# Expert weight copies shared between two engines, a closer order of the result gathers, and an earlier split of the second biases, in a graph attention and routed experts kernel

## The chip, the cores and the metric

The kernel runs on one core of a Trainium2 chip. The metric is the device time of one launch in microseconds (us); lower is better. Engines are named as the profile names them: PE (TensorE, matmuls), PEld (its weight loads), DVE (VectorE), ACT (ScalarE), POOL (GpSimd) and SP (SyncE, which only issues DMAs here).

## The reference, cut to what matters

```python
x = x + gnn(layernorm(x), adj, W, a_1, a_2, a_12, W_1, W_2)     # 16 graphs of 512 nodes, 128 features
x = x + ffn(layernorm(x), gate_w, gate_b, w1, b1, w2, b2, gamma, beta)

def ffn(x, ...):                                   # 8192 tokens, 16 experts, 2 of them per token
    gate_logits = x @ gate_w + gate_b
    topk_vals, topk_idx = top_k(gate_logits, 2)
    topk_w = softmax(topk_vals)
    h = relu(einsum('bsh,ehf->bsef', x, w1) + b1)              # H = 128, F = 256
    expert_out = einsum('bsef,efh->bseh', h, w2) + b2
    y = x + sum(topk_w * take(expert_out, topk_idx))
    return (y - mean(y)) / sqrt(var(y) + eps) * gamma + beta
```

gnn is dense attention over each graph's 512 nodes with a mask from adj, followed by an ELU. Everything is float32.

## The kernel before, in words

**Graph stage.** The function `turns` (three places on each engine) runs a software pipeline over the 16 graphs: turn k works on graph k (scores, mask, exponentials), on graph k-1 (attention values), on graph k-2 (ELU, second layer norm) and on graph k-3 (gate, top two experts, and the place of each token in a table ordered by expert). DVE's part of a turn is the function `body` at about line 1200: it ends, for what concerns us, with `mask(k + 1)` (L1089, tile no_edge), `slot(k - 3)` and `rows(k - 2)` (L1153, tile row_out). POOL scatters the 4 x 2 blocks of 128 normalised rows of graph k-4 into the table in DRAM, `expert_bins`, by indirect DMAs (`scatter_row`, L587). The order of instructions on each engine is written out by hand; engines wait for each other on semaphores.

**Second biases.** b2 (16 x 128) is cut into three bfloat16 parts whose sum is the float32 value. `bias_cut` on DVE (L1186 to L1194) has five small steps, each waiting for the one before. SP stores the parts to DRAM and loads them back in another layout, `b2_sum`, at graph numbers SPLIT_AT + 2 and SPLIT_AT + 3 of its own loop. Before, SPLIT_AT is 9, bias_cut is the first work of turn 9, and b2 itself is loaded at graph 4 of SP's loop. POOL clears b2_sum in turn 1. PE reads b2_sum only in the tile stage.

**Tile stage.** The table has NT = 158 real tiles of 128 tokens, each of one expert: 95 from graphs 0 to 9, then 63 from graphs 10 to 15. They go in batches of BT = 4. For a batch, SP loads the rows (`xg`), PE transposes them (L1006), ACT copies the transposes (`tokens_copy`, L780), DVE copies the tile's expert's first weights from w1_all to a ring w1_cur of WS = 12 places (`weights_copy`, L1351, 128 x 256 float32, SBUF to SBUF), PE multiplies (`first`, L1019), ACT adds the bias and applies the ReLU (`hidden_relu`, L789), PE adds b2_sum and multiplies by the second weights (`second`, L1032 and L1034), DVE scales and adds the token's row (`out_of`, L1382, tile y), and SP stores y to `expert_results` (L527). DVE issues the four weight copies of batch b+3 back to back ahead of out_of of batch b's first tile. PE's `first` waits on one semaphore for them, s_w1. There is one ring of w1_cur for all.

**Gathers.** POOL first finishes the scatters of the last graphs, then issues 16 x 8 = 128 indirect DMAs (`gather_results`, L640), in order: gather n of graph g brings, for 128 tokens, the result of one of their two experts into yy. Before gather n of graph g POOL waits until out_of has made `tiles_for_gather(g, n)` tiles:

```python
paced = last_tile(0) + 1 + (g * TPG * K + n) // BURST * (BURST + 1)
return min(max(last_tile(g) + 1, paced), NT)
```

last_tile(0) is 22, so with BURST = 4 each four gathers are held until five more tiles are made, and the last 20 gathers until all 158 are. Before the first gather of a graph POOL also waits until the results that the graph needs are stored.

**Final norm.** STATS gives for each graph the tile after whose out_of DVE adds up the two results of each token (`final_stats`, L1388, two operands in SBUF) and takes statistics: tile 46 + 10 g. It waits there for the graph's eight gathers, with out_of of the next tiles behind it. CENTRE, FINAL, ROOT and STORE follow it at fixed distances (1, 5, 7 and 28 tiles); ROOT is on ACT (L797), STORE on SP. What does not fit ahead of tile 158 is done behind the loop. The last graph is done in two halves (L1490 to L1505).

Of the kernel before, what the change touches and what calls it, by code (L numbers as in the profile page):

```python
# [19 lines left out]
def graph_attention_and_routed_experts(nc, x, adj, W, a_1, a_2, a_12, W_1, W_2, gate_w, gate_b, w1, b1, w2, b2,  # L20
                                       gamma, beta, out):
    G, N, D = x.shape
# [14 lines left out]
    BT = 4  # L37
    WS = 12
# [17 lines left out]
    VB = 4  # L56
    RB = 4
    PARTS = 3
    BURST = 4

    bins = [nc.dram_tensor(f"expert_bins_{u}", (sum(PLACES[:u + 1]) * P, ROW), F32, kind="Internal").ap()
            for u in range(2)]
# [4 lines left out]
    with ExitStack() as ctx:  # L67
# [3 lines left out]
        def sem(name):  # L71
            return ctx.enter_context(nc.semaphore(name))
# [137 lines left out]
        s_xg = [sem(f"tokens_loaded_{u}") for u in range(XS // BT)]  # L210
        s_tx, s_xgt = sem("xgT_done"), sem("xgT_copied")
        s_mm1, s_hr = sem("hidden_done"), sem("hidden_relu_made")
        s_w1 = sem("expert_w1_copied")
        s_mm2, s_y = sem("expert_out_done"), sem("expert_out_made")
        s_st = [sem(f"results_stored_{u}") for u in range(SG)]
        s_place = sem("places_made")
# [97 lines left out]

            return t if t < REAL[0] else t - REAL[0] + PLACES[0]

        STATS = {g: 46 + 10 * g for g in range(G - 2)}
        CENTRE = {g: n + 1 for g, n in STATS.items()}
        FINAL = {g: n + 5 for g, n in STATS.items()}
        ROOT = {g: n + 7 for g, n in STATS.items()}  # L320
# [41 lines left out]
        def batch(b):  # L362

            return range(BT * b, min(BT * b + BT, NT))
# [63 lines left out]
        def sums_of(g):  # L428

            return acc[:, g % AB, :]  # L430

        LATE = 5
        SPLIT_AT = 9
        CUTS = 5
        GATE_STEPS, SLOT_STEPS = 3, 6

# [8 lines left out]
        @block.sync  # L445
        def _(sp):
            x_v = x.rearrange("g (i p) d -> g p i d", p=P)
            adj_v = adj.rearrange("g (i p) j -> g p i j", p=P)
            def bcast(v, n):
                return v.rearrange("(a n) -> a n", a=1).to_broadcast((P, n))  # L450

            def load_x(g):
                sp.dma_start(xg_of(g), x_v[g]).then_inc(s_x[g % 3], 16)

            def load_adj(g):
                wait_for(sp, s_mask, g)
                sp.dma_start(adj_sb[:, :, :], adj_v[g]).then_inc(s_adj, 16)

            def blank(u, c):
                at = (c * CH + (PLACES[0] if u else 0)) * P  # L460
                sp.dma_start(bins[u][at:at + CH * P, :].rearrange("(p t) r -> p t r", p=P),
                             xg[:, 0:CH, :]).then_inc(s_blank_bins[u][c], 16)

            load_x(0)
            sp.dma_start(a2_sb[:, :], a_2).then_inc(s_first_w, 16)
            sp.dma_start(a1_sb[:, :], a_1).then_inc(s_first_w, 16)
            load_adj(0)
            load_x(1)
            sp.dma_start(gate_sb[:, :], gate_w).then_inc(s_gate_w, 16)
            sp.dma_start(gate_bias[:, :], bcast(gate_b, E)).then_inc(s_gate_w, 16)  # L470
            load_x(2)
            sp.wait_ge(s_blank, 1)
            blank(0, 0)
            sp.dma_start(results[REAL[0] * P:PLACES[0] * P, :], xg[:, 0, 0:D]).then_inc(s_blank_results, 16)
            for g in range(1, G):
                load_adj(g)
                if g in (1, 3, 5, 7, 9):
                    blank(0, (g + 1) // 2)
                if g in (10, 11, 13, 15):
                    blank(1, (g - 9) // 2 if g > 10 else 0)  # L480
                if g + 2 < G:
                    load_x(g + 2)
                if g == 2:
                    sp.dma_start(b1_rows[:, :], b1.rearrange("e (c p) -> (e c) p", p=P)).then_inc(s_late, 16)
                    sp.dma_start(gamma_all[:, :], bcast(gamma, D)).then_inc(s_late, 16)
                    sp.dma_start(beta_all[:, :], bcast(beta, D)).then_inc(s_late, 16)
                if g == 4:
                    sp.dma_start(w2_sb[:, :].rearrange("p (a d) -> p a d", d=D),
                                 w2.rearrange("e (c p) d -> p (e c) d", p=P)).then_inc(s_late, 16)
                if g == 4:  # L490
                    sp.dma_start(b2_rows[:, :], b2).then_inc(s_b2, 16)
                if g == 6:
                    sp.dma_start(w1_all[:, :, :], w1.rearrange("e p f -> p e f")).then_inc(s_late, 16)
                if g == SPLIT_AT + 2:
                    sp.wait_ge(s_cut, CUTS)
                    sp.dma_start(bias_parts.rearrange("j e d -> e j d"), b2_part[:, :, :]).then_inc(s_parts, 16)
                if g == SPLIT_AT + 3:
                    sp.wait_ge(s_parts, 16)
                    sp.wait_ge(s_cleared, 1)
                    for j in range(PARTS):  # L500
                        sp.dma_start(b2_sum[32 * j:32 * j + 1, :],
                                     bias_parts[j:j + 1].rearrange("j e d -> j (e d)")).then_inc(s_b2_sum, 16)

            out_v = out.rearrange("g (i p) d -> g p i d", p=P)

            def store(g):
                sp.wait_ge(s_fo, g + 1)
                sp.dma_start(out_v[g], xg_of(g)).then_inc(s_out, 16)

            def load_tokens(b):  # L510
                for r in loads(b):
                    u = 0 if r[0] < REAL[0] else 1
                    if r[0] in (0, REAL[0]):
                        for g in range(GROUPS[u][1] - RB, GROUPS[u][1]):
                            bin_wait(sp, g)
                    wait_for(sp, s_y, r[-1] - XS + 1)
                    v = r[0] % XS
                    sp.dma_start(xg[:, v:v + len(r), :],
                                 bins[u][pos(r[0]) * P:(pos(r[-1]) + 1) * P, :].rearrange("(t p) r -> p t r", p=P)).then_inc(
                        s_xg[r[0] // BT % (XS // BT)], 16)  # L520

            def store_results(t):
                r = stored_as(t)
                if r:
                    sp.wait_ge(s_y, r[-1] + 1)
                    v = y_slot(t)
                    sp.dma_start(results[pos(t) * P:(pos(r[-1]) + 1) * P, :].rearrange("(t p) d -> p t d", p=P),  # L527
                                 y[:, v:v + len(r), :]).then_inc(s_st[group_of(t) % SG], 16)

            for n in range(NT + SD):  # L530
                if n < NT and n % BT == 0:
                    load_tokens(n // BT)
                if n >= SD:
                    store_results(n - SD)
                if graph_at(n, STORE) is not None:
                    store(graph_at(n, STORE))
            for g in range(begun(STORE, NT + SD), G - 1):
                store(g)
            for h in range(2):
                sp.wait_ge(s_half_out, h + 1)  # L540
                sp.dma_start(out_v[G - 1][:, 2 * h:2 * h + 2, :],
                             xg_of(G - 1)[:, 2 * h:2 * h + 2, :]).then_inc(s_out, 16)
            sp.wait_ge(s_out, 16 * (G + 1))
# [105 lines left out]
        def _(act):  # L649
# [133 lines left out]
            def hidden_relu(p):  # L783
# [8 lines left out]
                for t in (2 * p, 2 * p + 1):  # L792
                    experts.ahead(pos(t))

            def final_root_of(g):
                act.wait_ge(s_fvar, g + 1)
                nc.scalar.activation(final_root[:, g % VB, :], final_var[:, g % VB, :], ACT.Sqrt).then_inc(s_root, 1)  # L797
# [19 lines left out]
            for b in range(1, BATCHES):  # L817
                for p in pairs(b):
                    hidden_relu(p)
                if b + 2 < BATCHES:  # L820
                    tokens_copy(b + 2)
                if b == 1:
                    rows_copy(g - 1)
                if b == 2:
                    gate_weights(g - 1)
                    rows_out(g - 1)
                if b == 3:
                    rows_copy(g)
                if b == 4:
                    gate_weights(g)  # L830
                    rows_out(g)
                    act.preload_act_table(ACT.Sqrt)
                for t in batch(b):
                    if graph_at(t, ROOT) is not None:
                        final_root_of(graph_at(t, ROOT))
# [5 lines left out]
        def _(pe):  # L841
# [167 lines left out]
            def first(b):  # L1009

                pe.wait_ge(s_xgt, b + 1)
                for p in pairs(b):
                    if p < 4:
                        pe.wait_ge(*graph_reads[hidden_bank(p)])
                    wait_for(pe, s_hr, p - 3)
                    pe.wait_ge(s_w1, 2 * p + 2)
                    for t in (2 * p, 2 * p + 1):
                        for c in range(FC):
                            m1 = mm(hidden_of(t, c), w1_cur[:, t % WS, c * P:(c + 1) * P], xgT[:, t % NB, :], start=True,  # L1019
# [59 lines left out]
        def _(dve):  # L1079
# [98 lines left out]
            def first_stats(g):  # L1178
                dve.wait_ge(s_x[g % 3], 16 * (g // 3 + 1))
                stats(g, 0, s_bn1, s_mv1)  # L1180
# [16 lines left out]
            def body(k, b, h):  # L1197
# [6 lines left out]
                if k == -1:  # L1204
# [1 line left out]
                    mask(0)  # L1206
                    feature_shift(1)
                    return
                if k == SPLIT_AT:
                    bias_cut()  # L1210
                if has(k, 0):
                    scores(k, 0)
                if has(k, 2):
# [2 lines left out]
                    scores(k, 1)  # L1216
                if has(k, -2):
                    first_stats(k + 2)
                if k == GROUPS[0][1] + 3:
                    tile_table(0)  # L1220
                if has(k, 3):
# [131 lines left out]
            def weights_copies(b):  # L1353

                for t in batch(b):
                    weights_copy(t)
                    experts.ahead(pos(t))

            experts = TileNumbers(dve, expert_i, E - 1)
# [189 lines left out]
```

## Time and profile before

| what | us |
|---|---|
| timed runs, median of 3 | 490.79 (488.13 to 491.48) |
| the profiled execution, its own time | 489.58 |
| its span, from the first to the last instruction | 487.8 |
| PE busy | 424.2 |
| DVE busy | 389.5 |
| POOL busy | 332.3 |
| ACT busy | 319.2 |

The rows further down come from that one profiled execution. Their times are us from the start of the span; a duration in a summary over many instructions is in us where it is a total and in ns where it is a mean. "Idle before" is the time for which the engine did nothing ahead of an instruction, and what stands behind "<-" is what ended it; "issue" means nothing that the profile shows.

### The profile page before, as it was taken

The numbers are of one execution on the slowest core, as the hardware profiler recorded it, in microseconds if no ns is written. First come the engines' busy times: TensorE is split into PE (matmuls) and PEld (weight loads), VectorE is DVE, ScalarE is ACT, GpSimd is POOL, SyncE is SP. The second block draws the span as 40 slices with busy tenths as digits, with TensorE's granted clock in tenths as the row PEclk, the third lists the DMA queues.
The fourth block names the chain that finished last, engine by engine and source line by source line (L and its number), as shares of the span: only waits on it lengthen the run. The fifth ranks groups of instructions, "written<-read, shape, count | busy, mean of one in ns | idle before, by whom it ended". The sixth has DMA issues, their size and how long they took to land.

```text
span 487.8 us, 11586 instructions
## 1 busy us (share of the span) xinstructions
PE 424.2 (87%) x3215; PEld 366.1 (75%) x3215; DVE 389.5 (80%) x1800; ACT 319.2 (65%) x859; POOL 332.3 (68%) x336
## 2 busy tenths in 40 slices
PE   6899999999989999989989899999999999991000
PEld 5477777787767877767778799999999999991000
DVE  5546799999899999998778777689988879797544
ACT  3688988888978889877746476656566556460000
POOL 2412157888777888866585768778778777777772
PEclk9999999999999999999989899999999999996555
DMA  8635864754653537328111455657767777655222
GB/s 252 208 122 194 261 227 161 242 190 142 233 205 114 196 124 234 131 86 273 39 41 33 121 157 148 174 140 203 194 189 192 201 198 187 162 147 138 73 71 65
DMA packets 82275, 78.84 MB, mean 162 GB/s; under 512 B 7795, under 2 KB 67619, under 8 KB 80934
## 3 DMA queue, kind: packets, MB, share of 16 engines
q1 hardware_dynamic: 73446, 60.99, 41.6%
q0 software_dynamic: 8192, 16.86, 12.0%
q8 instruction: 28, 0.46, 0.4%
q10 hardware_dynamic: 576, 0.26, 0.2%
q14 instruction: 33, 0.27, 0.2%
HBM read 44.44 MB, written 33.65 MB: 160 GB/s over the span
## 4 chain that ended last, share of the span: by engine, by line
DVE 40%; PE 40%; issue 9%; POOL 6%; ACT 3%; DMA 1%; DVEq 1%; POOLq 0%; SPq 0%
PE bank L1034 15%; PE bank L1019 13%; POOL yy L640 6%; DVE bn L1095 5%; DVE prob L1111 4%; DVE no_edge L1089 3%; PE bank L1006 3%; DVE row_out L1153 3%; DVE z L1124 2%; DVE x_sb L1136 2%; DVE mv L1100 2%; DVE top_no L1265 2%; DVE x_sb L1132 2%; PE bank L1032 2%; DVE top L1260 1%
## 5 line engine op out<-in xcount | busy, mean ns | idle before, releaser
L587 POOL DMA_INDIRECT expert_bins<-row_out,slots x128 | 141.7, 1107 | 39.7 <-issue 32.5
L640 POOL DMA_INDIRECT yy<-expert_results,slots x128 | 137.7, 1076 | 39.0 <-issue 32.9
L789 ACT ACTIVATE hidT<-bank,b_cols 128x128 f32<-128x128 f32 x316 | 86.8, 383 | 54.2 <-PE bank L1019 48.3
L1034 PE MATMUL bank<-w_sb,hidT 128*128 x632 | 93.9, 291 | 0.0
L1034 PEld LDWEIGHTS bank<-w_sb,hidT 128*128 128x128 f32 x632 | 84.7, 195 | 2.0
L1019 PE MATMUL bank<-xgT,w_cur 128*128 128x128 f32 x632 | 79.1, 279 | 0.0
L1019 PEld LDWEIGHTS bank<-xgT,w_cur 128*128 128x128 f32 x632 | 75.2, 195 | 0.2
L886 PEld LDWEIGHTS bank<-vh,probT 128*128 128x128 f32 x512 | 63.2, 192 | 15.0 <-issue 13.9
L886 PE MATMUL bank<-vh,probT 128*128 128x128 f32 x512 | 65.5, 276 | 0.7 <-ACT probT L672 0.7
L1382 DVE SCALAR_TENSOR_TENSOR y<-bank,xg 128x128 f32<-128x128 f32 x158 | 47.1, 343 | 23.5 <-PE bank L1034 22.7
L878 PE MATMUL bank<-featT,qT 128*128 128x512 f32 x128 | 65.3, 592 | 0.0
L681 ACT ACTIVATE prob<-prob,row_min 128x512 f32<-128x512 f32 x64 | 46.1, 720 | 22.2 <-DVE row_min L1111 22.0
L1111 DVE CUSTOM_DVE_ANT_0 prob<-bank,relu 128x512 f32<-128x512 f32 x64 | 42.6, 680 | 17.4 <-ACT relu L677 17.3
L573 POOL TENSOR_SCALAR var_eps<-mv 128x4 f32<-128x4 f32 x32 | 9.4, 292 | 64.9 <-DVE mv L1100 64.6
L578 POOL TENSOR_TENSOR rstd<-var_eps,half 128x4 f32<-128x4 f32 x32 | 48.3, 1509 | 2.7
L797 ACT ACTIVATE final_root<-final_var 128x4 f32<-128x4 f32 x16 | 3.5, 219 | 58.6 <-DVE final_var L1403 58.6
L677 ACT ACTIVATE relu<-bank 128x512 f32<-128x512 f32 x64 | 37.7, 591 | 5.4 <-PE bank L878 3.3
L672 ACT COPY probT<-bank 128x512 f32<-128x512 f32 x64 | 35.9, 586 | 5.0 <-PE bank L868 5.0
L1351 DVE COPY w_cur<-w_all 128x256 f32 x158 | 36.2, 290 | 2.0 <-issue 1.6
L868 PEld LDWEIGHTS bank<-ident,prob 128*128 128x128 f32 x256 | 30.5, 145 | 9.1 <-issue 7.6
L868 PE MATMUL bank<-ident,prob 128*128 128x128 f32 x256 | 36.4, 274 | 0.1
L1032 PE MATMUL bank<-b_sum,ones_bf 96*128 x158 | 35.4, 224 | 0.0
(145 smaller groups left out, 763.2 us busy)
## 6 DMA issues: line engine op xcount, KB each, us to landing
adj_sb<-in_adj_dram SPq DMA_DIRECT2D x16, 1024.0 KB, 6.3
expert_bins<-xg SPq DMA_DIRECT2D x10, 1032.0 KB, 9.8
expert_results<-y SPq DMA_DIRECT2D x78, 128.0 KB
xg<-expert_bins SPq DMA_DIRECT2D x38, 258.0 KB, 3.9
x_sb<-in_x_dram SPq DMA_DIRECT2D x16, 256.0 KB
out_dram<-x_sb SPq DMA_DIRECT2D x15, 256.0 KB
expert_bins<-row_out,slots POOLq DMA_INDIRECT x128
w_all<-in_L_ffn_w_dram SPq DMA_DIRECT2D x1, 2048.0 KB, 13.6
```

Source lines behind the costliest of these rows:

```text
L578: nc.gpsimd.tensor_tensor(rstd[:, o:o + TPG], var_eps[:, o:o + TPG], half[:, o:o + TPG], ALU.pow).then_inc(done, 1)
L587: nc.gpsimd.indirect_dma_start(bins[u], bass.IndirectOffsetOnAxis(ap=slots[:, g, i, j:j + 1], axis=0), row_out[:, r, j, i, :], None).then_ ...
L640: nc.gpsimd.indirect_dma_start(yy[:, b, i, j * D:(j + 1) * D], None, results[0:rows, :], bass.IndirectOffsetOnAxis(ap=slots[:, g, i, j:j + 1],
L681: nc.scalar.activation(prob[:, i, :], prob[:, i, :], ACT.Exp, bias=row_min[:, i:i + 1], scale=-1.0, accum_out=tile_at(row_sum, k, i)).then ...
L789: r = nc.scalar.activation(hidT[:, t % NB, c * P:(c + 1) * P], hidden_of(t, c), ACT.Relu, bias=b1_cols[:, bass.ds(e * FC + c, 1)])
L868: last = nc.tensor.transpose(bank[2 + i % 2][:, c * P:(c + 1) * P], prob[:, i, c * P:(c + 1) * P], ident[:, :])
L878: mm(bank[i % 2][:, :], qT[:, b, i * P:(i + 1) * P], featT[:, b, :], start=False, stop=True).then_inc(s_s, 1)
L886: last = mm(bank[6][:, i * P:(i + 1) * P], probT[:, i, c * P:(c + 1) * P], vh[:, b, c, 0:D], start=(c == 0), stop=(c == TPG - 1))
L1019: m1 = mm(hidden_of(t, c), w1_cur[:, t % WS, c * P:(c + 1) * P], xgT[:, t % NB, :], start=True, stop=True)
L1034: m2 = mm(out_psum(t), hidT[:, t % NB, c * P:(c + 1) * P], w2_sb[:, bass.ds((e * FC + c) * D, D)], start=False, stop=(c == FC - 1))
L1111: V.tensor_tensor_reduce(prob[:, i, :], bank[i % 2][:, :], relu4[:, i % 2, :], -ALPHA, 3e38, ALU.add, ALU.min, row_min[:, i:i + 1]).then_i ...
L1382: V.scalar_tensor_tensor(out=y[:, y_slot(t), :], in0=out_psum(t), scalar=xg[:, v, D:D + 1], in1=xg[:, v, 0:D], op0=ALU.mult, op1=ALU.add). ...
```

## The change

The constant BURST goes from 4 to 8: eight gathers are held until nine more tiles are made. STATS goes from every tenth to every ninth tile. From tile 12 on the first weights of even tiles are copied by ACT, two tiles of each batch, right behind tokens_copy of the same batch; DVE keeps tiles 0 to 11 and the odd ones. PE waits on a semaphore of each. b2 is loaded at the start of SP's queue, behind the load of graph 2; SPLIT_AT is 0, and bias_cut stands behind first_stats in turn 0.

```diff
-    BURST = 4
+    BURST = 8
...
-        s_w1 = sem("expert_w1_copied")
+        s_w1, s_w1_late = sem("expert_w1_copied"), sem("expert_w1_copied_late")
...
-        STATS = {g: 46 + 10 * g for g in range(G - 2)}
+        STATS = {g: 46 + 9 * g for g in range(G - 2)}
...
+        FIRST_COPIES = 3 * BT
+
+        def copied_by_dve(n):
+
+            return min(n, FIRST_COPIES) + max(0, n - FIRST_COPIES) // 2
+
         LATE = 5
-        SPLIT_AT = 9
+        SPLIT_AT = 0
...
             load_x(2)
+            sp.dma_start(b2_rows[:, :], b2).then_inc(s_b2, 16)
             sp.wait_ge(s_blank, 1)
...
-                if g == 4:
-                    sp.dma_start(b2_rows[:, :], b2).then_inc(s_b2, 16)
...
+            def weights_copies(b):
+                for t in batch(b)[::2]:
+                    e = experts.of(pos(t))
+                    act.wait_ge(s_mm1, (t - WS) // 2 + 1)
+                    nc.scalar.copy(w1_cur[:, t % WS, :],
+                                   w1_all[:, bass.ds(e, 1), :].rearrange("p a f -> p (a f)")).then_inc(s_w1_late, 1)
...
                 if b + 2 < BATCHES:
                     tokens_copy(b + 2)
+                    weights_copies(b + 2)
...
-                    pe.wait_ge(s_w1, 2 * p + 2)
+                    pe.wait_ge(s_w1, copied_by_dve(2 * p + 2))
+                    wait_for(pe, s_w1_late, 2 * p + 2 - copied_by_dve(2 * p + 2))
...
-                if k == SPLIT_AT:
-                    bias_cut()
                 if has(k, 0):
                     scores(k, 0)
...
                 if has(k, -2):
                     first_stats(k + 2)
+                if k == SPLIT_AT:
+                    bias_cut()
...
                 for t in batch(b):
-                    weights_copy(t)
+                    if t < FIRST_COPIES or t % 2:
+                        weights_copy(t)
                     experts.ahead(pos(t))
```

## Rows read from the trace of the kernel before

**Rows 1.** Busy time in three stretches; columns PE, PEld, DVE, ACT, POOL, clock, DMA, GB/s

```profile
243.90:303.10 59.20, 54.41 (x474) 51.94 (x473) 45.13 (x223) 34.87 (x107) 43.44 (x40) 0.94 0.37 101
303.10:440.50 137.40, 137.40 (x1233) 135.81 (x1232) 117.61 (x494) 82.27 (x284) 107.56 (x98) 1.00 0.68 179
440.50:487.80 47.30, 0.49 (x4) 0.30 (x3) 25.73 (x116) 1.03 (x5) 30.09 (x30) 0.53 0.31 85
```

**Rows 2.** The chain that ended last, its last transfer

```profile
478.53 2.51 DMA yy<-expert_results,slots
```

**Rows 3.** The gathers, line 640: the page's group, and the line's durations

```profile
L640 POOL DMA_INDIRECT yy<-expert_results,slots x128 | 137.7, 1076 | 39.0 <-issue 32.9
...
L640 POOL DMA_INDIRECT yy<-expert_results,slots x128: 940/947/1871, 303.1 to 478.5; - x128
```

**Rows 4.** Who waited for whom: total us, times, longest

```profile
POOL yy L640 <- DVE y L1382: 6.1, 20, 0.3
```

**Rows 5.** Timeline, DVE and POOL: tile 20 made, tiles 142 and 143, gather 96

```profile
294.35 0.61 DVE L1382 SCALAR_TENSOR_TENSOR y<-bank,xg 128x128 f32<-128x128 f32 x2 [0.59 <-PE bank L1034]
...
431.51 0.60 DVE L1382 SCALAR_TENSOR_TENSOR y<-bank,xg 128x128 f32<-128x128 f32 x2
...
437.92 0.94 POOL L640 DMA_INDIRECT yy<-expert_results,slots  x1 [0.30 <-issue]
```

**Rows 6.** Timeline: gathers, each with what DVE ran across it

```profile
310.07 0.89 DVE L1351 COPY w_cur<-w_all 128x256 f32 x4
...
310.16 1.61 POOL L640 DMA_INDIRECT yy<-expert_results,slots  x1 [0.31 <-issue]
...
342.05 1.44 POOL L640 DMA_INDIRECT yy<-expert_results,slots  x1 [0.30 <-issue]
...
342.49 0.89 DVE L1351 COPY w_cur<-w_all 128x256 f32 x4
...
432.03 0.48 DVE L1351 COPY w_cur<-w_all 128x256 f32 x2
...
432.19 1.14 POOL L640 DMA_INDIRECT yy<-expert_results,slots  x1 [0.30 <-DVE y L1382]
...
459.49 0.69 DVE L1388 TENSOR_TENSOR acc<-yy 128x512 f32<-128x512 f32 x1 [4.50 <-DMA yy<-expert_results,slots]
459.60 1.39 POOL L640 DMA_INDIRECT yy<-expert_results,slots  x1 [0.30 <-issue]
```

**Rows 7.** Chain that ended last, masks of turns 8, 9, 10

```profile
136.16 1.14 DVE no_edge L1089
...
152.22 1.14 DVE no_edge L1089
...
166.85 1.14 DVE no_edge L1089
```

**Rows 8.** Timeline, DVE: the first step of bias_cut in turn 9

```profile
140.69 0.23 DVE L1186 CAST b_part<-b_rows 16x128 bf16<-16x128 f32 x1
```

**Rows 9.** Timeline, DVE, turn 0: end of the statistics, third scores

```profile
19.41 0.38 DVE L1100 BATCH_NORM_AGGREGATE mv<-bn 128x2 f32<-128x6 f32 x4
21.06 0.69 DVE L1111 CUSTOM_DVE_ANT_0 prob<-bank,relu 128x512 f32<-128x512 f32 x1 [1.27 <-ACT relu L677]
```

**Rows 10.** DMA issues: the load of b2; its last number is us to landing

```profile
b_rows<-in_L_ffn_b_dram SPq DMA_DIRECT2D x1, 8.0 KB, 12.4
```

**Rows 11.** Timeline, start of the tile stage: DVE's copies of batch 4, PE's wait

```profile
270.62 0.89 DVE L1351 COPY w_cur<-w_all 128x256 f32 x4
...
274.62 0.63 PE L917 MATMUL bank<-ident,row_out 128*128 128x128 f32 x4 [1.94 <-DVE slots L1322]
```

**Rows 12.** Timeline, POOL: first scatter of the last graph

```profile
289.90 0.96 POOL L587 DMA_INDIRECT expert_bins<-row_out,slots  x1 [1.62 <-DVE slots L1322]
```

**Rows 13.** Timeline, ACT: a copy from SBUF, and the wait of a usual batch

```profile
284.38 0.61 ACT L715 COPY row_out<-row_out 128x512 f32<-128x512 f32 x1
...
304.36 2.17 ACT L789 ACTIVATE hidT<-bank,b_cols 128x128 f32<-128x128 f32 x8 [1.80 <-PE bank L1019]
```

## The prediction

> **What bounds the kernel now.** I first read the table of busy time by stretches [rows 1]. It shows three regimes: the start of the tile stage (243.9 to 303.1), its steady part (303.1 to 440.5), where PE is busy for all of 137.40 us, and an end of 47.30 us in which PE is done and POOL and DVE alone work. The chain that ended last shows what that end is: a row of gathers, the last begun at 478.53 [rows 2], its transfer of 2.51 us and then some 7 us of DVE to the span's end at 487.8. So PE bounds the middle, but the end is set by when POOL has issued gather 128. A microsecond taken from POOL's line is a microsecond of the kernel; one taken from PE in the steady part is nothing, as long as the line is later.
>
> Is POOL's line held by its own speed or by the pacing? The 128 gathers begin at 303.1 and run to 478.5, 1.38 us apart on average, while the median one is 0.947 us and the least 0.940 [rows 3]. With the constant gap of 0.30 that is 1.25 us, which is the floor. The idle time, 39.0 us, is 128 such gaps; a wait that tiles ended never exceeds 0.3 us [rows 4], which is that gap too. The pacing agrees: tiles are made 137.16 us / 122 = 1.124 us apart [rows 5], five tiles per four gathers are 1.405 us per gather. That is about POOL's pitch, and it invites the reading that the pacing holds it. But gather 96 needs tile 142, made by 432.1, and begins at 437.92 [rows 5]: POOL is late by 5.8 us. It is behind all along, since its first gather waits for the scatters. POOL runs at its own speed, which is slower than the floor.
>
> What slows it: busy time is 137.7 [rows 3], 128 x 0.94 would be 120.3, so 17.4 us are stretch. Gathers laid over DVE's instructions show the pattern [rows 6]. Four weight copies run from 310.07 to 310.96; the gather begun at 310.16 ends at 311.77, 0.81 after them. The gather begun at 342.05 meets its four near its end: they end at 343.38, it ends at 343.49, 0.11 later. A group of only two copies (432.03 to 432.51) gives a gather ending at 433.33, 0.82 after. POOL stands until the group of copies is over. The sum over both operands in SBUF (L1388) does the same at 459.49: ends 460.18, gather ends 460.99. Sorting all 128 gathers like this, 39 touch copies and hold 12.7 us of the stretch, L1388 and L1490 hold some 2.9, the rest 1.6.
>
> The Trainium skill, SBUF: State Buffer, section "Who interferes with whom", says that such a copy on DVE takes a port pair shared with GpSimd for the whole instruction, that ACT waits for nobody, and that issue order decides who blocks. By that rule copies on ACT cost the gathers nothing. The trace agrees on DVE's side (above); no ACT copy of these weights is in it.
>
> **The change part by part.**
>
> *Copies on ACT: the gathers.* DVE's group per batch falls from four copies (0.89 us) to two (0.48) [rows 6]. How much stretch goes? A gather is hit when one of its two sensitive moments falls in the group, so the chance goes with the group's length, and the wait, the rest of the group, does too: the stretch goes with the square, (0.48/0.89)^2 = 0.29. Were it proportional only, 0.54. Of the 12.7 us about 0.8 is the small noise that all gathers have (39 x 0.02), which leaves 11.9. The square saves 8.4, the proportional rule 5.5; all of it would be 11.9, and nothing if the two copies hit as hard as four. I take 8.4: the hits in the steady part come at drifting phases, and around 310 the old groups locked onto each third gather (each stretched by 0.67), which a shorter group cannot do, since three gathers and one short wait are less than the 4.46 us of a batch.
>
> *The same for the last scatters.* From 289.90 [rows 12] to the first gather at 303.1 [rows 3] POOL issues eight scatters in 13.2 us where 8 x 1.25 = 10.0 is the floor. Of the 3.2 I take 1.4 as saved; a part is other work of DVE. Ends: 0 and 2.5.
>
> *Copies on DVE at the start.* The copies of batch 4 (0.89 at 270.62) stand ahead of the places of graph 14, for which PE then waits 1.94 us [rows 11]. Half of them off that path is 0.41 to 0.45. Against it, ACT's new copies of batch 3 stand ahead of its copy of transposed rows for the next gate. I take 0.3, ends -0.5 and 0.5 (up to 2 more if PE's shorter rest kept its clock, 0.94 in that stretch [rows 1]).
>
> *The cost on ACT.* The nearest row is a copy of 128 x 512 from SBUF, 0.61 us [rows 13]; one of half the columns is below that and above 0.22, DVE's. Two per batch are 0.45 to 1.22. ACT waits 1.80 us per usual batch for PE [rows 13], and its busy share is 82.27/137.40 = 60% [rows 1]. So the copies are hidden, and PE has its weights over a batch early: DVE's group comes three batches ahead, ACT's two. If that cover were gone, each microsecond of excess would come 33 times. Queued behind them on ACT are the ReLUs of the next batch and ROOT; PE needs those ReLUs one step later. The new wait of PE has nothing to wait for.
>
> The Trainium skill, VectorE: DVE Perf Modes, section on the TRN2 errata, prices a ScalarE copy from SBUF at 224 cycles plus its columns, at 1.2 GHz: an estimate of 0.40 us for 256 columns against DVE's 0.22, so the move costs more engine time than it frees. By it two copies would be 0.80 per batch, and the sum would stay as it is.
>
> *BURST 8.* The last 20 gathers were held until tile 158; now only the last 8 are, and eight gathers are allowed per nine tiles, 10.1 us, 1.26 per gather. Since the pacing releases nobody now, a looser one gives 0 by itself. It matters as permission: with the stretch gone POOL would need (134.84 - 8.4)/96 = 1.32 per gather, where 134.84 is 437.92 - 303.08, and the old pacing of 1.405 would have held it after some 70 gathers. Then about 5 us of the gain would have been lost. The new one does not bind. Nor do the stores: gather 80 needs tile 117 stored; by the pitch above that tile is made near 402, and POOL comes there at 300 + 80 x 1.32 = 405.6, which leaves 3.6 us for the store.
>
> *STATS every ninth tile.* DVE does the same 16 final norms, 13 instead of 12 ahead of tile 158, in time freed from the copies (its busy share was 117.61/137.40 = 86% [rows 1]). Its waits are the danger: graph 12's last gather is number 103; from a start near 300 it begins at 300 + 103 x 1.32 = 436 and lands 2.5 later [rows 2], 438.5; tile 154 is made near 293 + 134 x 1.124 = 443.6. Slack 5 us, no wait. Value 0.
>
> *Biases.* Masks of turns 9 and 10 were 16.06 apart, those of 10 and 11 14.63 [rows 7]; turn 9's bias_cut begins at 140.69 [rows 8] on DVE, which is the chain there. So turn 9 loses 1.43. In turn 0 DVE ends its statistics at 19.8 and waits 1.27 for ACT until 21.06 [rows 9]. A cut of about 1.35 fits that gap within 0.1. b2 must be there: issued near 5.0, behind SP's first eight issues, it took 12.4 to land in its old place [rows 10], hence 17.4. On SP one issue of about 0.5 us goes ahead of the first blank store, which nothing waits for; the stores and loads of the parts, at graphs 2 and 3, stand behind the loads of the masks, and the next mask is 12 us away. Value 1.4, ends 0.5 and 1.5. It shifts everything after it.
>
> **The sum.** 8.4 + 1.4 + 0.3 + 1.4 = 11.5, with 0 for pacing, STATS and ACT. The profiled execution's own time was 489.58 (1.78 around its span), so 478.1; the median of the runs is 490.79, 1.2 above it: forecast 479.3. The end after the last gather (9.3 us) stays.
>
> **The rivals.**
>
> *A. The collisions shrink less.* Two copies hit nearly as often since POOL's phase adapts, or L1388 and the others take their place. For it: POOL's waits are whole, up to the group's end; against: the row with two copies, stretched by 0.20 only. Gathers give 3 to 6 instead of 8.4: 482 to 485, say 483.
>
> *B. Nothing on the gathers.* The stretch belongs to something else that goes with the batch. Against: the ends at +0.81 and +0.11 repeat. Only 3.1 remains: 487.7.
>
> *C. The pacing was the bound* and the stretched gathers were hidden waits for tiles. Then all 128 run at the floor: last gather at 300 + 127 x 1.25 = 458.8 instead of 478.5, time 471. For: equal pitches of 1.38 and 1.405. Against: the lateness of 5.8.
>
> *D. Slower: ACT becomes the bound of the tile stage.* Place: ReLUs late behind the copies, PE waits in `second`. Price 33 x (2c - 1.8) for a copy of c us. The gathers of the last graph wait for tile 158 near 446 but come at 458 in the forecast, so 12 us of lateness cost nothing, and another 11.5 eat the gain: it decides from c = 1.25, twice the nearest row. At c = 1.35 the time is about 494.
>
> **Chances.** Forecast 0.62, A 0.20, B 0.09, C 0.05, D 0.04. The range 474.5 to 485.5 takes the forecast's ends (gathers near 11.9, scatters at 2.5 below; gathers near 3 above) and A; B, C and D, 0.18, stay out. A measurement tells about 1% here, 4.9 us: faster means under 485.9. The forecast, A and C give 0.87 faster, B 0.09 the same, D 0.04 slower.
>
> **What would show it.** Gathers in the tile stage about 1.32 apart instead of 1.40, their busy sum near 129 instead of 137.7; least duration still 0.94; a gather that meets two copies still ends 0.81 or 0.11 after them; last gather near 467, and more than 20 gathers left when PE is done, not 8; masks of turns 9 and 10 14.6 apart, turn 0 no longer than before; ACT's wait per batch 1.0 instead of 1.8, PE still at 100% of the stage. It is wrong if gathers stay 1.40 apart, if DVE waits long at L1388 ahead of tile 158, or if PE idles after 300.

## The result, and the profile after

Before: 489.96 us, the median of 10 runs (486.53 to 493.0). Changed: 474.93 us, the median of 10 (474.02 to 478.76). The ratio is 0.9704, interval 0.9671 to 0.9736. The forecast was 479.3, range 474.5 to 485.5: the time lies inside, near the low end, and 15.0 us went where 11.5 were forecast. The profiled execution took 474.76, its span is 473.0, so against the profiled one of before 14.8 us are to be placed.

The page of the changed kernel, with the gather group (columns as in rows 3; the line is now 645):

```profile
span 473.0 us, 11677 instructions
...
L645 POOL DMA_INDIRECT yy<-expert_results,slots x128 | 128.7, 1005 | 39.0 <-issue 31.1
```

And what the trace has of this source line (shortest, median and longest in ns, begin and end of the whole):

```profile
L645 POOL DMA_INDIRECT yy<-expert_results,slots x128: 940/944/1457, 297.4 to 463.8; - x128
```

The shortest gather and the gaps are those of before [rows 3]; only the stretch is less, 128.7 of busy time instead of 137.7. That is 9.0 us. The line also begins earlier: 297.35 instead of 303.08. Its head and tail in the timeline of POOL, first the first scatter of the last graph (before: 289.90 [rows 12]), then the first and the last gather:

```profile
286.03 0.96 POOL L592 DMA_INDIRECT expert_bins<-row_out,slots  x1 [1.39 <-DVE slots L1336]
...
297.35 1.25 POOL L645 DMA_INDIRECT yy<-expert_results,slots  x1 [0.31 <-issue]
...
463.80 0.94 POOL L645 DMA_INDIRECT yy<-expert_results,slots  x1 [0.30 <-issue]
```

From the last gather to the span's end it is 9.2 us (before 9.3), so the whole gain lies ahead of 463.80. The masks for turns 9, 10 and 11, made in turns 8, 9 and 10 as in rows 7, in the chain that ended last:

```profile
135.59 1.14 DVE no_edge L1103
150.59 1.14 DVE no_edge L1103
165.22 1.14 DVE no_edge L1103
```

The last of these stood at 166.85 [rows 7]. So, in four stretches: up to that mask 1.6 us; from there to the first scatter of the last graph 123.05 before and 120.81 after, 2.2; the eight scatters 13.18 and 11.32, 1.9; the gathers' line, 175.45 and 166.45, 9.0. With 0.1 at the end that is 14.8.

The second of these is at the start of the tile stage. The timeline of DVE and PE there, where before PE rested 1.94 us [rows 11]:

```profile
268.00 0.55 DVE L1365 COPY w_cur<-w_all 128x256 f32 x2
...
271.65 0.63 PE L930 MATMUL bank<-ident,row_out 128*128 128x128 f32 x4 [1.50 <-DVE slots L1336]
...
274.02 0.66 PE L1048 MATMUL bank<-w_sb,hidT 128*128 x4
```

The busy times of five microseconds about it, in the changed kernel and then in the one before (columns as in rows 1; the granted clock is the last but two):

```profile
272.00:277.00 5.00, 4.30 (x37) 3.93 (x36) 1.93 (x10) 0.80 (x2) 3.78 (x5) 1.00 0.39 109
```

```profile
275.00:280.00 5.00, 5.00 (x32) 4.68 (x30) 1.63 (x7) 0.59 (x1) 3.78 (x5) 0.66 0.30 95
```

The rest is 1.50, and behind it the granted clock stays at 1.00, the upper of the two levels (2.4 GHz); four matmuls of the second weights take 0.66. Before, the mean was 0.66, a stretch partly at the lower level (1.2 GHz), and three such groups took 1.17 each.

How much of the 2.2 us is this? From the end of PE's rest to the first scatter of the last graph it is 15.28 us before (274.62 to 289.90) and 14.38 in the changed kernel (271.65 to 286.03): 0.9. The rest itself is 0.4 shorter. The remaining 0.9 stands ahead of the rest, where ACT waits for the first batch's hidden values. The kernel before, the changed kernel, and a second profile of the changed kernel (after_again, below):

```profile
252.83 2.18 ACT L789 ACTIVATE hidT<-bank,b_cols 128x128 f32<-128x128 f32 x8 [5.15 <-PE bank L1019]
```

```profile
250.31 2.17 ACT L794 ACTIVATE hidT<-bank,b_cols 128x128 f32<-128x128 f32 x8 [4.24 <-PE bank L1033]
```

```profile
251.75 2.18 ACT L794 ACTIVATE hidT<-bank,b_cols 128x128 f32<-128x128 f32 x8 [5.15 <-PE bank L1033]
```

PE multiplies by the first weights there, at a mean granted clock of 0.56, 0.63 and 0.55 in the three profiles; the sixteen matmuls take 3.49, 3.10 and 3.50. The second profile of the same kernel does not have this 0.9, so it can't be put down to the change.

The turn where the biases are cut now, DVE's timeline: the last step of the cut and the third scores, which stood at 21.06 behind a wait of 1.27 [rows 9]:

```profile
20.66 0.21 DVE L1208 CAST b_part<-b_rest 16x128 bf16<-16x128 f32 x1
20.91 0.69 DVE L1125 CUSTOM_DVE_ANT_0 prob<-bank,relu 128x512 f32<-128x512 f32 x1
```

And ACT in a usual batch of the changed kernel, where it waited 1.80 [rows 13]:

```profile
316.63 0.78 ACT L804 COPY w_cur<-w_all 128x256 f32 x2
...
318.62 2.17 ACT L794 ACTIVATE hidT<-bank,b_cols 128x128 f32<-128x128 f32 x8 [1.20 <-PE bank L1033]
```

Two copies take 0.78: the second begins 0.31 after the first, and each lasts 0.47. The Trainium skill's figure for a ScalarE copy from SBUF (VectorE: DVE Perf Modes, the section on the TRN2 errata) gave an estimate of 0.80 for two: for the pair this trace agrees; a single copy at 0.47 is longer than the 0.40 of that estimate.

### The profile page after: what moved, and what is told of

Same layout as the page of the kernel before. It is cut to its first block, busy times and chain, and to the rows that moved or that the text cites. A ratio compares the mean times of both kernels' runs of the same rounds, so it can differ in the third digit from the quotient of the medians.

```text
span 473.0 us, 11677 instructions
## 1 busy us (share of the span) xinstructions
PE 422.9 (89%) x3215; PEld 364.9 (77%) x3215; DVE 375.0 (79%) x1727; ACT 340.2 (72%) x932; POOL 321.5 (68%) x336
## 4 chain that ended last, share of the span: by engine, by line
PE 41%; DVE 40%; issue 9%; POOL 5%; ACT 3%; DVEq 1%; DMA 1%; ACTq 0%; POOLq 0%
PE bank L1048 15%; PE bank L1033 14%; DVE bn L1109 5%; DVE prob L1125 4%; POOL yy L645 4%; DVE no_edge L1103 3%; PE bank L1019 3%; DVE row_out L1167 3%; DVE z L1138 2%; DVE x_sb L1150 2%; DVE mv L1114 2%; DVE top_no L1279 2%; DVE x_sb L1146 2%; PE bank L1046 2%; DVE top L1274 1%
## 5 line engine op out<-in xcount | busy, mean ns | idle before, releaser
L592 POOL DMA_INDIRECT expert_bins<-row_out,slots x128 | 139.4, 1089 | 39.1 <-issue 32.8
L645 POOL DMA_INDIRECT yy<-expert_results,slots x128 | 128.7, 1005 | 39.0 <-issue 31.1
L1048 PE MATMUL bank<-w_sb,hidT 128*128 x632 | 92.5, 288 | 0.0
L1048 PEld LDWEIGHTS bank<-w_sb,hidT 128*128 128x128 f32 x632 | 83.4, 192 | 1.9
L899 PEld LDWEIGHTS bank<-vh,probT 128*128 128x128 f32 x512 | 63.3, 192 | 14.1 <-issue 13.9
L921 PE MATMUL bank<-W,featT 128*128 128x256 f32 x128 | 30.3, 379 | 0.0
## 6 DMA issues: line engine op xcount, KB each, us to landing
expert_results<-y SPq DMA_DIRECT2D x78, 128.0 KB
```

The costliest lines, as they stand in the source:

```text
L592: nc.gpsimd.indirect_dma_start(bins[u], bass.IndirectOffsetOnAxis(ap=slots[:, g, i, j:j + 1], axis=0), row_out[:, r, j, i, :], None).then_ ...
L645: nc.gpsimd.indirect_dma_start(yy[:, b, i, j * D:(j + 1) * D], None, results[0:rows, :], bass.IndirectOffsetOnAxis(ap=slots[:, g, i, j:j + 1],
L899: last = mm(bank[6][:, i * P:(i + 1) * P], probT[:, i, c * P:(c + 1) * P], vh[:, b, c, 0:D], start=(c == 0), stop=(c == TPG - 1))
L1048: m2 = mm(out_psum(t), hidT[:, t % NB, c * P:(c + 1) * P], w2_sb[:, bass.ds((e * FC + c) * D, D)], start=False, stop=(c == FC - 1))
```

## The experiments

All ratios are to the kernel before, on the same chip, with their intervals. Three chips were used, on which the kernel before took 489.1 us (act_only, burst4, no_act, split_only), 487.2 (double_copy, double_memset, start_on_dve, stats10) and 489.0 (after_again, stats10_again, three_on_act, four_on_act). Times in us are comparable only within such a group.

### Which part carries the gain

**act_only.** The changed kernel with BURST 4, STATS every tenth tile and the biases as before.

```diff
-    BURST = 8
+    BURST = 4
-        STATS = {g: 46 + 9 * g for g in range(G - 2)}
+        STATS = {g: 46 + 10 * g for g in range(G - 2)}
-        SPLIT_AT = 0
+        SPLIT_AT = 9
```

> Theory (nearly all of the gain is the copies on ACT: shorter groups on DVE stretch the gathers less, the last scatters less, and PE keeps its clock at the start of the tile stage): 9.0 + 1.9 + 2.3 of the 14.8 us stay, so about 476.5 to 478, ratio about 0.973. The pacing of 4 per 5 tiles holds the gathers back a little in the middle, but the 20 that it leaves behind tile 158 at 1.25 us each end where the free line ended. Rival (BURST 8 and STATS 9 carry much of it): over 482.

Measured: 483.3 us, ratio 0.9891 (0.9852 to 0.9930). The theory missed and the rival's number came (over 482): the copies alone bring about a third. Their effect on the start is there (PE's rest 1.51, no slow group behind it, first gather at 299.0). But the gathers' line took 172.7 us, not 166.5: its busy sum is 131.0, 2.3 more than in the changed kernel, and its idle time 42.9 instead of 39.0, held by the pacing at gathers 56, 60, 72, 76, 88 and 92.

**burst4.** Only BURST goes back.

```diff
-    BURST = 8
+    BURST = 4
```

> The prediction said that the old pacing would hold the freed line and cost about 5 us of the gain: 480. What the trace of after now says: gather 108, the first of the last 20, was issued at 439.94 there, about when tile 158 is made, so holding it until then costs under 1.5 us: 475 to 476.5.

Measured: 483.0 us, ratio 0.9879 (0.9842 to 0.9916), that is 8 us slower than the changed kernel. The expectation was wrong, and the text on record ahead of the result was nearer: it said 5 us. The gathers' line, its waits by this kernel's trace, and two places where it stood:

```profile
L645 POOL DMA_INDIRECT yy<-expert_results,slots x128: 938/945/1458, 298.5 to 472.4; - x128
...
  DVE y L1397: 14.7, 29
```

```profile
436.19 0.94 POOL L645 DMA_INDIRECT yy<-expert_results,slots  x1 [1.20 <-DVE y L1397]
...
447.22 0.94 POOL L645 DMA_INDIRECT yy<-expert_results,slots  x1 [1.35 <-DVE y L1397]
```

In the kernel before no such wait was longer than the constant gap of 0.3 [rows 4]; here several are. The last row is gather 108. The changed kernel issued it at 439.94, here it waited for tile 158 and went at 447.22: 7.3 us, of which 1.2 come from ahead of the line. Each hold is small, but the line has no slack to make it up, since behind a hold each gather costs its 1.25 us. My expectation asked only about the last release, but the holds begin at gather 56, and at gather 92 the line was already 5.7 us behind the changed kernel's (425.0 against 419.3). It also took tile 158 for made at about 440: here it was made at 446.95, 5.4 later than in the changed kernel, since the held gathers keep DVE waiting at the norm of graph 12, with the last tiles behind it:

```profile
442.92 0.69 DVE L1403 TENSOR_TENSOR acc<-yy 128x512 f32<-128x512 f32 x1 [3.34 <-DMA yy<-expert_results,slots]
```

This second wait is not what the 8 us hang on: in act_only, with norms every tenth tile, tile 158 was made at 442.2, and gather 108 still came only at 446.84.

**no_act.** The other side: BURST 8, STATS 9 and the early split, all copies on DVE.

```diff
-        FIRST_COPIES = 3 * BT
+        FIRST_COPIES = NT
```

(ACT's loop then copies nothing.)

> Theory: gathers stay 1.40 us apart, PE's clock falls at the start of the tile stage as before, only the 1.6 us of the earlier bias split stay: about 488.5, ratio 0.997. DVE now waits at L1388 for gathers from graph 7 on, up to some 4 us at graph 12, which POOL's line covers. Rival (BURST 8 releases the gathers by itself): under 480. Rival (those waits reach PE and cost): over 492.

Measured: 486.5 us, ratio 0.9953 (0.9931 to 0.9975), with the expected 0.997 inside. The loose pacing and the closer norms without the copies bring nothing that can be told from the early split alone (next run). Gathers 138.2 us busy, from 299.56 to 475.51. One thing was not expected: the eight last scatters took 11.8 us (287.75 to 299.56) where they take 13.2 before, though all copies are on DVE. In split_only and double_copy they take 13.2. DVE does wait for gathers at the norms. Who waited for whom in the steady part, then three of those waits in DVE's timeline:

```profile
DVE acc L1403 <- DMA yy<-expert_results,slots: 11.3, 6, 3.7
...
PE bank L1046 <- DVE y L1397: 2.5, 4, 1.4
```

```profile
404.08 0.69 DVE L1403 TENSOR_TENSOR acc<-yy 128x512 f32<-128x512 f32 x1 [2.91 <-DMA yy<-expert_results,slots]
...
416.08 0.69 DVE L1403 TENSOR_TENSOR acc<-yy 128x512 f32<-128x512 f32 x1 [2.83 <-DMA yy<-expert_results,slots]
...
426.89 0.69 DVE L1403 TENSOR_TENSOR acc<-yy 128x512 f32<-128x512 f32 x1 [0.69 <-DMA yy<-expert_results,slots]
```

They reach PE, and the last tile is made at 451.1 instead of 441.6. Even so the end does not move, as POOL's line is later.

**split_only.** The kernel before with the early load of b2 and the split in turn 0 (the changed kernel with BURST 4, STATS 10, FIRST_COPIES = NT).

> Theory: turn 9 is shorter by 1.4 us, turn 0 no longer, and everything behind shifts: ratio 0.9965 to 0.9970, about 1.5 us. Rival (the shift is taken up by a wait further on, since POOL or PE is late at the start of the tile stage): 1.000.

Measured: 487.3 us, ratio 0.9965 (0.9939 to 0.9992): as expected. In the chain that ended last its masks stand at 135.51, 150.50 and 165.13, the last 1.7 earlier than before [rows 7].

### Is it that POOL stands while DVE copies?

**double_copy.** The changed kernel; DVE makes each of its copies twice, first into a spare tile. ACT keeps its half.

```diff
+                if t >= FIRST_COPIES:
+                    wait_for(dve, s_spare, spares[0] - 3)
+                    V.tensor_copy(spare[:, spares[0] % 4, :], w1_all[:, bass.ds(e, 1), :].rearrange("p a f -> p (a f)")).then_inc(s_spare, 1)
+                    spares[0] += 1
                 V.tensor_copy(w1_cur[:, t % WS, :], w1_all[:, bass.ds(e, 1), :].rearrange("p a f -> p (a f)")).then_inc(s_w1, 1)
```

> The changed kernel, with a second copy of the same weights into a spare tile ahead of each of DVE's two copies of a batch: ACT keeps its half, DVE's groups are four copies long again. Theory (a gather stands while such a group runs, so the stretch goes with the group's length, and more than linearly): stretch back to some 15 to 17 us, gathers 1.40 apart in the tile stage, time 483 to 486. Rival (the gain came with the copies' work leaving DVE's way, not with POOL standing): whatever DVE's load costs shows in the memset twin too, and the two are alike.

Measured: 486.0 us, ratio 0.9957 (0.9936 to 0.9977). In us this is the upper end of what the theory gives, but this chip is the faster one: the ratio is above that of the range (486 of 490 is 0.992). Nearly the whole gain is gone, since the start of the tile stage and the scatters went back too, which the expectation had left out.

**double_memset.** The twin: the spare tile is cleared instead.

```diff
-                    V.tensor_copy(spare[:, spares[0] % 4, :], w1_all[:, bass.ds(e, 1), :].rearrange("p a f -> p (a f)")).then_inc(s_spare, 1)
+                    V.memset(spare[:, spares[0] % 4, :], 0.0).then_inc(s_spare, 1)
```

> The twin: instead of the second copy DVE clears a spare tile of the same size, which is as much DVE time or more and reads nothing. Theory: gathers are not stretched by it, busy sum stays within 2 us of 128.7, time 475 to 477. Rival (DVE's load as such): 483 to 486 like the twin.

Measured: 477.8 us, ratio 0.9812 (0.9777 to 0.9846). The gather line of double_copy, then that of double_memset:

```profile
L647 POOL DMA_INDIRECT yy<-expert_results,slots x128 | 136.5, 1066 | 39.0 <-issue 31.4
```

```profile
L647 POOL DMA_INDIRECT yy<-expert_results,slots x128 | 128.0, 1000 | 39.0 <-issue 29.3
```

The two differ only in what DVE does for some 0.27 us per tile (a memset 0.27, a copy 0.29). Copies put 8 us of stretch back into the gathers, memsets put back none. Both begin the line near 301, where stats10 on the same chip begins it at 298.3: the longer groups on DVE bring back PE's longer rest with slow groups behind it (next run), and the eight scatters take 12.9 us in the twin instead of 11.3. So the twin is 0.8 us above the expectation, and 1.8 above stats10. The pair separates copies from DVE's load for the gathers alone.

The Trainium skill (SBUF — State Buffer, "Who interferes with whom") says that a DVE copy in a 2-port mode holds a port pair shared with GpSimd for the whole instruction, and that the other engine blocks meanwhile; here the pair of runs agrees, 136.5 against 128.0.

### The start of the tile stage

**start_on_dve.** The changed kernel, with all copies of batches 3 to 5 on DVE.

```diff
-        FIRST_COPIES = 3 * BT
+        FIRST_COPIES = 6 * BT
-                for t in batch(b)[::2]:
+                for t in (t for t in batch(b) if t >= FIRST_COPIES and t % 2 == 0):
```

> The changed kernel, with all copies of batches 3, 4 and 5 on DVE as before. Theory: PE's rest ahead of the last graph's transposes is 1.94 us again instead of 1.50, the matmuls behind it run at the lower clock again, and the first gather comes 2 to 2.5 us later: 477 to 477.5, ratio to before 0.975. Rival (the clock there falls or not by chance): 475 to 475.5.

Measured: 475.8 us, ratio 0.9751 (0.9724 to 0.9779). The ratio is what was expected, but the times do not show a loss: the interval overlaps that of the changed kernel (0.9671 to 0.9736, on another chip), and on its own chip start_on_dve is as fast as stats10 below (476.0), which keeps the copies on ACT. What can be read is the trace. PE behind its rest:

```profile
273.70 0.63 PE L930 MATMUL bank<-ident,row_out 128*128 128x128 f32 x4 [1.86 <-DVE slots L1336]
...
274.98 1.17 PE L1048 MATMUL bank<-w_sb,hidT 128*128 x4
276.04 1.17 PE L1048 MATMUL bank<-w_sb,hidT 128*128 x4
277.11 1.17 PE L1048 MATMUL bank<-w_sb,hidT 128*128 x4
```

The slow groups are back. All fourteen profiles fall in line: where the rest is 1.86 to 2.15 (before, no_act, split_only, double_copy, double_memset, start_on_dve) two or three groups take over 1 us; where it is 1.05 to 1.51 (the other eight) none does. From the rest's end to the first scatter it takes 15.1 to 16.4 us in the six and 14.4 in all the eight. So in the profiled executions it isn't chance, and the slow groups cost 0.8 to 0.9 us (2.0 in split_only), beside the 0.4 of the rest. Whether every unprofiled execution has them, no trace shows: the profiled one of start_on_dve is the slowest of its six (477.6, the fastest 474.5).

### What is left

**stats10.** The changed kernel with norms every tenth tile.

```diff
-        STATS = {g: 46 + 9 * g for g in range(G - 2)}
+        STATS = {g: 46 + 10 * g for g in range(G - 2)}
```

> The changed kernel with final norms after every tenth tile again. Theory: POOL's line sets the end, so nothing changes: 474.5 to 475.5. One DVE wait of 3.3 us at a final norm ahead of tile 158 goes. Rival (the closer norms are what keeps the end short): over 477.

Measured: 476.0 us, ratio 0.9766 (0.9739 to 0.9792), which looked like a loss of 0.6% against a ratio from another chip. It was run again beside the changed kernel.

**after_again** and **stats10_again**, on one chip:

> The changed kernel itself, beside the next three on one chip, so that differences of 1 us can be read. Expected ratio to before 0.970 to 0.973. Its trace should show the same three signs as the first one: PE's rest of 1.50, no slow matmuls behind it, gather busy sum near 128.7.

> The changed kernel with norms after every tenth tile, on the same chip as the changed kernel. Theory (POOL's line sets the end, the norms' place is free): within 0.5 us of it. Rival (the place of the norms is worth what the last call seemed to show, 0.6%): 2 to 3 us slower.

Measured: 475.6 us, ratio 0.9716 (0.9677 to 0.9756), a gain of 13.4 us, and 475.9 us, ratio 0.9732 (0.9695 to 0.9769). The place of the norms is worth nothing that these times can tell, 0.3 us between medians. PE's rest, the fast groups behind it and the busy sum (128.1) repeat in the first. One thing does differ: gather 80 (see below) stands for 1.49 and 2.87 us in the two profiles with norms every tenth tile, and for 0.30 and 0.65 in the two with every ninth.

**three_on_act** and **four_on_act**: three, or all four, of a batch's copies on ACT from tile 12 on.

```diff
+        def on_act(t):
+
+            return t >= FIRST_COPIES and t % 4 in (0, 1, 2)
...
-                for t in batch(b)[::2]:
+                for t in (t for t in batch(b) if on_act(t)):
...
-                    if t < FIRST_COPIES or t % 2:
+                    if not on_act(t):
```

> Three of each batch's four copies on ACT, one on DVE, from tile 12 on. Theory: DVE's group is 0.29 us, the stretch by copies nearly goes, gathers' busy sum about 126.5 instead of 128.7, 2 us faster than the changed kernel. ACT's third copy of 0.37 us fits in the 1.0 us that it still waits per usual batch. Rival (ACT becomes late): PE idles in the tile stage, but POOL's line covers up to 10 us of that, so at worst no change.

> All four copies of a batch on ACT from tile 12 on. ACT then has 2.8 + 4 x 0.37 = 4.3 us per batch of 4.46, plus roots and register loads, so it is at its limit and PE should be late by some us at tile 158, behind POOL's cover of about 10. Theory: gathers' busy sum near 126, 2 to 3 us faster than the changed kernel. Rival (ACT sets the pace of the tiles, gathers wait for tiles): no faster, or slower, with POOL waits of over 1 us for y.

Measured: 475.3 us, ratio 0.9724 (0.9686 to 0.9763), and 475.8 us, ratio 0.9736 (0.9695 to 0.9777): no faster than the changed kernel. The stretch at copies did fall, from 4.1 us to 1.8 and 0. The whole busy sum is 126.1 and 127.1, which is hardly below the 126.5 to 128.7 of the four profiles with two copies on ACT: with four on ACT the gathers that meet DVE's other work over two operands in SBUF hold 6.6 us instead of 4.1. ACT did keep up: PE is busy 139.41 of the 139.60 us of the steady part with three, 140.79 of 141.20 with four. What took most of the rest is one place in POOL's line, gather 80; first in three_on_act, then in four_on_act, then in the changed kernel:

```profile
404.05 0.98 POOL L649 DMA_INDIRECT yy<-expert_results,slots  x1 [2.05 <-issue]
```

```profile
403.29 0.94 POOL L649 DMA_INDIRECT yy<-expert_results,slots  x1 [2.71 <-DMA expert_results<-y]
```

```profile
403.61 0.94 POOL L645 DMA_INDIRECT yy<-expert_results,slots  x1 [0.30 <-DMA expert_results<-y]
```

Gather 80 is the first of graph 10, the first whose tiles are in the second group. With BURST 8 it needs 118 tiles made and their results stored. The faster lines come there too early and stand for 2.05 and 2.71 us (of the first the profile names no cause). In this profile the changed kernel arrives just when the store has landed; in after_again it stands there for 0.65. So it sits at the corner of two bounds; no version here beats it.

## Why the prediction was right or wrong

The forecast time came out, and so did its largest term, with its mechanism. Of the smaller terms one was mis-sized, and one is in part luck.

**Gathers: right, 8.4 forecast, 9.0 measured.** Sorting each profile's gathers by what DVE ran across them, those that touch copies hold 12.7 us of stretch before, 4.1 in the changed kernel, 1.8 with three copies on ACT and 13.6 in double_copy. Groups are 0.89, 0.48, 0.28 and again four copies long. Less the 0.8 of small noise, the first three are 11.9, 3.3 and 1.0: 1, 0.28 and 0.08, where the squares of the lengths are 1, 0.29 and 0.10. The other profiles repeat this: 12.9 and 14.1 us at copies with four on DVE (no_act, split_only), 3.6 to 4.7 with two. Rival A, a lesser shrinking, and rival B, none, fall here. So does C: with BURST 8 and all copies on DVE the gathers stay at 138.2.

**Scatters: 1.4 forecast, 1.9 measured, in part luck.** With groups of two copies they take 11.3 us in all seven profiles. With four they take 13.2 in three, but 11.8 in no_act: there the groups fall otherwise on the scatters. So between 0.5 and 1.9 belongs to the shorter groups.

**Biases: right, 1.4 forecast, 1.6 measured** up to the mask at 165.22, 1.7 in split_only. The part of bias_cut's old place is 1.4: the two turns that end at 136.16 and 152.22 took 31.0 together, and 29.6 after (120.96 to 150.59), the same in all twelve kernels that cut in turn 0. The masks that I had expected 14.6 apart are 15.0 apart (135.59 to 150.59); the turn ahead of them gave the other part. Two small things I had not forecast repeat in the twelve: the second mask comes 0.3 to 0.4 sooner behind the first (10.6 to 10.7 instead of 11.0), and the turns up to the mask at 120.96 take 0.3 more; no run settles why. What is over 1.5 is a shift of the whole trace, as the first mask begins anywhere from 11.98 to 13.77.

**The start of the tile stage: mis-sized, and it is the step that failed.** I took 0.3 for half of batch 4's copies off the path, and wrote "up to 2 more if PE's shorter rest kept its clock" as an end of the range, left out of the sum. That end is what came: PE's rest fell from 1.94 to 1.50, the clock stayed up, three groups at 1.17 became 0.66 each. The stretch measured 2.2, of which 1.3 is this (0.4 of rest, 0.9 behind it) and repeats in after_again; the other 0.9 lies ahead of the rest and does not. start_on_dve brings the slow groups back. The rows for it were at hand: the slow groups stood directly behind the rest. With 1.3 in place of 0.3 the sum is 12.5, of 14.8; what is left is about 0.6 at the gathers, 0.5 at the scatters, 0.2 at the biases and that 0.9.

**BURST 8: right as "0 by itself", and as permission mis-sized.** no_act against split_only shows the 0; burst4 shows the permission, 8 us, where I wrote 5. I had placed the hold after some 70 gathers and at 1.405 apart; it begins at gather 56, comes in steps of four gathers, and in burst4 the tiles themselves are late at the norms. The slack at gather 80 was mis-sized too: I had left 3.6 us for the store, and the changed kernel has none.

**STATS: right within what can be measured,** 0. **ACT: right,** the copies are covered, though ACT's wait per batch is 1.20 and not 1.0; rival D needed copies of 1.25 us, they last 0.47. (Its price for 1.35 was mis-added: 33 x 0.9 less 12 is 17.7, so 497 and not 494.) Of the other signs, the gathers of the tile stage are 1.32 apart as forecast, and the last gather came at 463.8 instead of near 467.

## What to carry to other kernels

An indirect gather issued by POOL costs its engine 1.25 us here, and more while DVE copies from SBUF to SBUF; lay DVE's long copies on ACT where it has idle time, and expect the stretch that is left to go about with the square of the group's length, as 0.89, 0.48 and 0.28 us did here. A pacing that releases nobody is not harmless: it is the next bound as soon as the paced line gets faster, so loosen it together with the edit that frees the line. And where a short wait of PE is followed by slow matmuls (1.17 instead of 0.66 here), price the clock with the wait. A part of a difference that a second profile of the same kernel does not repeat is not the change's.

## What the runs showed of the hardware

Not copies only: DVE's additions over two operands in SBUF stretch gathers too. In the changed kernel, DVE and POOL (line 1386 adds beta to x_sb):

```profile
304.58 0.68 DVE L1386 SCALAR_TENSOR_TENSOR x_sb<-x_sb,beta_all 128x512 f32<-128x512 f32 x1
...
304.70 1.38 POOL L645 DMA_INDIRECT yy<-expert_results,slots  x1 [0.30 <-DVE y L1397]
```

The addition ends at 305.26 and the gather at 306.08, 0.82 later, the same distance as behind an early copy [rows 6]. In the changed kernel's gathers such additions stretch only those whose beginning they cover; ten that cover the end are not stretched (0.01 at most). Copies hit the beginning and the end. The Trainium skill (SBUF — State Buffer, "Who interferes with whom") says that a DVE instruction with two SBUF inputs contends with a GpSimd instruction that reads SBUF, not with one that only writes it; the trace agrees if the beginning of a gather is where it reads its row numbers, which no run here isolates. ACT's copies left no mark that can be seen: with all of them on ACT, the gathers of four_on_act that meet none of DVE's operations over two operands in SBUF hold 0.2 us of stretch in all.
